# Gate and up weights as the stationary operand, fetched per tile into two buffers

## The chip, the cores and the metric

One core of a Trainium2 chip. The metric is the device time of one execution in microseconds, as the median of several runs. TensorE does matmuls and transposes, VectorE and ScalarE read its results in PSUM, GpSimd does elementwise work and issues some transfers, SyncE (SP) issues most transfers. All run from their own instruction streams, in order, and meet at semaphores.

## The reference

Two transformer-like layers on 8192 rows (32 sequences of 256) of 128 columns. Each layer adds an attention branch and a feed-forward branch to its input. The change is in the second layer, whose two branches are

```
attention, per sequence, 16 heads of 8 columns:
    scores = q k^T / sqrt(8) * decay(distance);  softmax;  times v;  output projection
mixture of 8 experts, 2 per row, hidden width 512:
    g = x Wgate[e]^T;  u = x Wup[e]^T;  h = g * sigmoid(g) * u
    out += weight(row, e) * (h Wdown[e]^T)
```

All of it is in float32; the attention scores are made from bf16 parts that add up to the float32 operands.

## The kernel before

**Stages.** The first layer takes up to about 540 us. A routing stage follows: it picks two experts per row and gives each row a place in a list that is sorted by expert and padded so that each tile of 128 rows has one expert; `table` holds, for each of the tiles, the first row and the column of its expert's weights. The last stage runs attention and experts together.

**Batches.** The last stage handles 32 sequences, one per batch `n`. A batch has 16 slots (`UNITS`), one per head. In each slot TensorE makes the scores of a head (L1391) and turns those of an earlier head (L1352); VectorE scales them and takes the maximum (L1619), GpSimd or ScalarE subtracts, ScalarE takes the exponential (L1460); every fourth slot the values are multiplied (L1360). The first 5 batches (`FREE`) have attention alone, the next 23 (`MB`) also 6 expert tiles each (`TPB`), the last 4 (`LAST`) gather the experts' results instead.

**The order inside a batch** is written out by hand. `SLOT_OPS` puts the projections of the next batch and the output of the last in slots, `TILE_OPS` the expert operations: `gu` of tiles 0 to 5 in slots 0, 3, 5, 8, 10 and 12; `hT` in 2, 5, 7, 10, 12 and 14; `yx` in 4, 6, 9, 11, 13 and 15. Each engine walks the same slots.

**An expert tile.** `gu` (L1329): the tile's turned rows in `yx` are the stationary operand, and the gate and up weights in `wgm` and `wum` move, 512 columns each, into one of two G banks and the one U bank. The two tensors hold all 8 experts; they are loaded in the routing stage (L942) and the tile's column `col` picks the expert. ScalarE takes tanh of the gate (L1451), VectorE makes h in `hh` with two instructions (L1547, L1549). h has rows in partitions, so `hT` (L1334) turns it with four transposes and ScalarE copies it to `hT` (L1455). `yx` multiplies by the down weights (L1339, four matmuls) and turns the rows of a later tile (L1343) from `xr`; VectorE copies both to `yx` (L1555). GpSimd loads `xr` (L1249) and SP stores the result rows (L1259).

**SP's stream.** In each batch SP waits for the first scores, then does `stack(n + 1)`: it waits until the bf16 parts of q and k of the next batch are ready (`parts_done`, which VectorE marks in slot 5), writes 384 KB of parts to DRAM (L1265), waits for that, and issues twelve copies of 64 KB that lay the parts over the partitions of `qst` and `kst`, 8 rows each (L1270). Then it stores the six tiles' result rows as they come. TensorE waits for `stacked` at the start of the next batch.

**The last batches** gather result rows by indirect transfers (L1716) into places that lie in the memory of `wgm` and `wum`.

Of the kernel before, what the change touches and what calls it, by code (L numbers as in the profile page):

```python
# [8 lines left out]
ALU = mybir.AluOpType  # L9
# [3 lines left out]
P = 128  # L13
# [27 lines left out]
def build(nc, h, w_lr_t, att, wf_t, ln_gamma, ln_beta, w_gate_up, w_down, w_qkv_t, qk_bias, v_bias,  # L41
# [14 lines left out]
    with ctx:  # L56
# [25 lines left out]
        DUMMY = NE * RG  # L82
        wgm = sb("wgm", [P, NE * HID])
        wum = sb("wum", [P, NE * HID])
        wdm = sb("wdm", [P, NE * HID])
# [846 lines left out]
        with nc.Block() as block:  # L932
            @block.sync
            def _(sp):
                for dst, src in ((wqkv[:, :], w_qkv_t), (wo[:, :], w_out_t), (qkb[:, :], qk_bias),
                                 (vb[:, :], v_bias.broadcast_to((P, D))), (ob[:, :], out_bias.broadcast_to((P, D))),
                                 (wgt[:, :], wg_t), (bgb[:, :], bg.broadcast_to((P, NE))),
                                 (dd[:, :], distance_decay.broadcast_to((P, 1)))):
                    sp.dma_start(dst, src).then_inc(w1_loaded[0], 16)
                for dst, src in ((wgm, w_gate_t), (wum, w_up_t), (wdm, w_down_t)):  # L940
                    flat = src.rearrange("p e n -> p (e n)") if len(src.shape) == 3 else src.rearrange("p e c n -> p (e c n)")
                    sp.dma_start(dst[:, :], flat).then_inc(w1_loaded[1], 16)  # L942
                sp.wait_ge(zeroed, 1)
                sp.dma_start(x_rows[DUMMY:DUMMY + P, :], zero_tile).then_inc(w1_loaded[1], 16)
                sp.wait_ge(w1_loaded[0], 128)
                sp.wait_ge(w1_loaded[1], 64)

# [196 lines left out]
        TILE_OPS = {}  # L1144
        for op, slots in (("hT", (2, 5, 7, 10, 12, 14)), ("gu", (0, 3, 5, 8, 10, 12)), ("yx", (4, 6, 9, 11, 13, 15))):
            for i, s in enumerate(slots):
                TILE_OPS.setdefault(s, []).append((op, i))
# [35 lines left out]
        xr = [sbm(f"xr{i}", [P, D]) for i in range(NX)]  # L1183
        hh = sbm("hh", [P, HID])
        hT = sbm("hT", [P, HID])
        yx = [sbm(f"yx{i}", [P, 2 * D]) for i in range(TPB)]
# [5 lines left out]
        gu_full, tanh_done, h_done = sem("m_gu"), sem("m_tanh"), sem("m_h")  # L1192
        hT_full, hT_copied, yx_full, yx_copied = sem("m_hT"), sem("m_hT_copied"), sem("m_yx"), sem("m_yx_copied")
        dve_passed, pool_passed, sp_passed = sem("m_dve_passed"), sem("m_pool_passed"), sem("m_sp_passed")
# [4 lines left out]
        x_in, y_out = [sem(f"m_x_in{i}") for i in range(NX)], [sem(f"m_y_out{i}") for i in range(TPB)]  # L1199
        scattered = sem("m_scattered")  # L1200
        va_ones, stack_zeroed = sem("m_va_ones"), sem("m_stack_zeroed")

        GB = 7
        GPB = 2 * GB
        assert GPB * LAST + 2 * LAST == NT and GB * D <= NE * HID
        g1 = [wgm[:, i * D:(i + 1) * D] for i in range(GB)]
        g2 = [wum[:, i * D:(i + 1) * D] for i in range(GB)]
        gathered = [sem(f"gathered{i}") for i in range(GB)]
# [46 lines left out]
        with nc.Block() as block:  # L1255
            @block.sync
            def _(sp):
# [3 lines left out]
                def stack(k, j):  # L1261
# [6 lines left out]
                    for r, (a, b) in enumerate(PAIRS):  # L1268
                        for s, dst, part in ((0, qst[j], a), (1, kst[j], b)):
                            sp.dma_start(dst[r * HD1:(r + 1) * HD1, :].rearrange("d (h n) -> d h n", n=S),  # L1270
                                         parts_dram[j].rearrange("(h d) a s n -> a s d h n", d=HD1)[part, s])\
                              .then_inc(stacked, 16)

                def body(n, j, kind):
                    tiles = kind == MOE
                    sp.wait_ge(scores, n * UNITS + 1)
                    sp.sem_inc(sp_passed, 1)
                    stack(n + 1, 1 - j)
                    if tiles:
                        for i in range(TPB):  # L1280
                            t = tile(n, i)
                            sp.wait_ge(yx_copied, t + 3)
                            sp.sem_inc(sp_passed, 1)
                            store_rows(i, t)
                    if kind == GATHER:
                        t = (n - NB + LAST) * GPB
                        store_out(t, t + GPB)
# [10 lines left out]
                stack(0, 0)  # L1298
                batches(sp, body, lambda: None, lambda: None, unroll=True)
                store_out(NT - 2 * LAST, NT)  # L1300
# [7 lines left out]
            def _(pe):  # L1308
# [13 lines left out]

                def op_expert(op, i, n, j, col):

                    t, G_BANK = tile(n, i), g_bank(i, j)
                    if op == "gu":
                        pe.wait_ge(yx_copied, t + 1)
                        for b, w in ((G_BANK, wgm), (U_BANK, wum)):
                            mm = pe.matmul(b[:, :], yx[(i - 2) % TPB][:, D:2 * D], w[:, bass.ds(col, HID)], start=True, stop=True)  # L1329
                        mm.then_inc(gu_full, 1)  # L1330
                    elif op == "hT":
                        pe.wait_ge(h_done, t + 1)
                        for c in range(HC):
                            mm = pe.transpose(G_BANK[:, c * P:(c + 1) * P], hh[:, c * P:(c + 1) * P], ident[:, :])  # L1334
                        mm.then_inc(hT_full, 1)
                    else:
                        pe.wait_ge(hT_copied, t + 1)
                        for c in range(HC):
                            mm = pe.matmul(G_BANK[:, 0:D], hT[:, c * P:(c + 1) * P], wdm[:, bass.ds(col + c * D, D)],  # L1339
                                           start=(c == 0), stop=(c == HC - 1))  # L1340

                        pe.wait_ge(x_in[(i + 2) % NX], (n - FREE) * 32 + ((i + 2) // NX + 1) * 16)
                        mm = pe.transpose(G_BANK[:, D:2 * D], xr[(i + 2) % NX][:, :], ident[:, :])  # L1343
                        mm.then_inc(yx_full, 1)
# [38 lines left out]
                def body(n, j, kind):  # L1383
                    tiles = kind == MOE
                    first = isinstance(n, int) and n == 0
                    col = {}
                    pe.wait_ge(stacked, (n + 1) * 16 * 2 * len(PAIRS))
                    for s in range(UNITS):
# [15 lines left out]
                        for op, i in TILE_OPS.get(s, []) if tiles else []:  # L1404
                            if op == "gu":
                                col[i] = pe.value_load(table[0:1, bass.ds(TT + tile(n, i), 1)], min_val=0,
                                                       max_val=(NE - 1) * HID)
                            op_expert(op, i, n, j, col[i])

# [21 lines left out]
            def _(act):  # L1431
# [17 lines left out]
                def tanh(n, i, j):  # L1449
                    act.wait_ge(gu_full, tile(n, i) + 1)  # L1450
                    act.activation(hh[:, :], g_bank(i, j)[:, :], ACT.Tanh, scale=0.5).then_inc(tanh_done, 1)  # L1451

                def hidden_T(n, i, j):
                    act.wait_ge(hT_full, tile(n, i) + 1)
                    act.activation(hT[:, :], g_bank(i, j)[:, :], ACT.Copy).then_inc(hT_copied, 1)  # L1455

# [14 lines left out]
                def body(n, j, kind):  # L1471
                    tiles = kind == MOE
                    first = isinstance(n, int) and n == 0
                    for s in range(UNITS):
                        for op in SLOT_OPS.get((s - 1) % UNITS, []):
                            m = n if s else n - 1
                            if op[:2] in ("nT", "aT", "pv") and not (first and op in BEFORE):
                                evacuate(op, use(m, op))
                        for op, i in (TILE_OPS.get(s - 1, []) if tiles else []):
                            if op == "gu":  # L1480
                                tanh(n, i, j)
                            elif op == "hT":
                                hidden_T(n, i, j)
                        if s >= LAG or not first:
                            exp(n, s)
                        if not tiles:
                            subtract(n, s)
                        if s == 2:
                            split_a(n + 1)
                        if s == 4:  # L1490
                            split_b(n + 1)
# [17 lines left out]
            def _(dve):  # L1509
# [33 lines left out]
                def hidden(n, i, j):  # L1543

                    t = tile(n, i)
                    dve.wait_ge(tanh_done, t + 1)
                    dve.scalar_tensor_tensor(hh[:, :], hh[:, :], 1.0, g_bank(i, j)[:, :], ALU.add, ALU.mult).then_inc(h_half, 1)  # L1547
                    dve.wait_ge(h_half, t + 1)
                    dve.scalar_tensor_tensor(hh[:, :], hh[:, :], 0.5, U_BANK[:, :], ALU.mult, ALU.mult).then_inc(h_done, 1)  # L1549

# [112 lines left out]
            def _(pool):  # L1663
# [46 lines left out]
                for i in range(TPB):  # L1710
                    pool.wait_ge(y_out[i], MB * 16 + 16)
                for t in range(NT):
                    if t >= GB:
# [62 lines left out]
```

## Time and profile before

| | |
|---|---|
| median of 3 runs | 1953.91 us (1953.1 to 1955.56) |
| profiled execution, its time | 1954.75 us |
| its span, first to last instruction | 1952.9 us |
| mean granted TensorE clock | 0.888 |
| TensorE busy / VectorE / GpSimd / ScalarE | 1472.4 / 1340.8 / 981.6 / 879.3 us |
| moved by DMA | 91.44 MB |

Busy times are sums over the whole span; stages differ in which engine is full. A wait is told as the idle time before an instruction and what released it. The granted clock is 1.0 at 2.4 GHz and 0.5 at 1.2 GHz.

### The profile page before, as it was taken

The page shows a single profiled execution, that of the slowest core. Times are in us where ns is not written, and L with a number is a line of the kernel's source. Part 1 is how long each engine was busy: PE and PEld are TensorE (multiplying, and loading weights), DVE is VectorE, ACT ScalarE, POOL GpSimd, SP SyncE. Part 2 cuts the span into 40 slices and gives each one's busy share as a digit, 9 for nine tenths or more (in the row PEclk, how much of TensorE's full clock was granted, in tenths as well). Part 3 has the DMA queues.
Part 4 walks back from the last instruction along what each step waited for, and adds up shares of the span by engine and source line. Part 5 has one row for each costly group of instructions (what it writes and reads, how often), then busy time and mean ns, then how long its engine had stood idle before and what let it go on. Part 6 is the DMA issues. An engine that isn't in the chain of part 4 may idle for free.

```text
span 1952.9 us, 39264 instructions
## 1 busy us (share of the span) xinstructions
PE 1472.4 (75%) x9869; PEld 1049.2 (54%) x9870; DVE 1340.8 (69%) x4228; ACT 879.3 (45%) x1801; POOL 981.6 (50%) x1373
## 2 busy tenths in 40 slices
PE   2547466656672377599999999999999999997664
PEld 1436344444472245366666666666666666665443
DVE  7889799999847355366666666666666666665665
ACT  1431342424231378544444454444444444445664
POOL 1433366666600777644444444444444444446776
PEclk9778787878755699899999999999999999998877
DMA  3000000000030344322332223322223322234454
GB/s 107 0 0 0 1 0 0 0 0 0 1 139 0 79 89 94 76 42 50 53 53 45 44 40 55 53 47 46 40 52 52 51 46 42 48 52 68 102 111 97
DMA packets 105270, 91.44 MB, mean 47 GB/s; under 512 B 13392, under 2 KB 92048, under 8 KB 104832
## 3 DMA queue, kind: packets, MB, share of 16 engines
q1 hardware_dynamic: 92192, 64.15, 19.0%
q0 software_dynamic: 13024, 26.70, 5.2%
q8 instruction: 19, 0.31, 0.1%
q14 instruction: 35, 0.29, 0.1%
HBM read 55.60 MB, written 35.19 MB: 46 GB/s over the span
## 4 chain that ended last, share of the span: by engine, by line
PE 38%; POOL 9%; DVE 8%; issue 8%; DMA 3%; DVEq 1%; ACT 0%; POOLq 0%; ACTq 0%
PE bank L1329 13%; POOL moe_x_rows L1692 6%; PE bank L1352 5%; PE bank L1360 5%; PE bank L1339 5%; PE bank L1391 4%; PE bank L1334 3%; DVE sc L1619 3%; DMA wum<-moe_y_rows,back 2%; DVE hh L1547 2%; POOL wgm L1716 1%; DVE qk L1514 1%; POOL wum L1716 1%; PE bank L1319 1%; PE bank L1379 1%
## 5 line engine op out<-in xcount | busy, mean ns | idle before, releaser
L1619 DVE CUSTOM_DVE_ANT_0 sc<-bank,decay 128x256 f32<-128x256 f32 x1024 | 392.3, 421 | 381.9 <-PE bank L1391 365.6
L1672 POOL TENSOR_SCALAR sc<-sc,rmx 128x256 f32<-128x256 f32 x736 | 358.8, 498 | 452.0 <-DVE rmx L1619 449.1
L1460 ACT ACTIVATE pt<-bank 128x512 f32<-128x512 f32 x512 | 304.3, 594 | 246.0 <-PE bank L1352 231.6
L1352 PE MATMUL bank<-ident,sc 128*128 128x128 f32 x2048 | 321.7, 280 | 12.7 <-ACT sc L1467 12.5
L1352 PEld LDWEIGHTS bank<-ident,sc 128*128 128x128 f32 x2048 | 247.4, 144 | 32.4 <-ACT sc L1467 24.4
L1391 PE MATMUL bank<-kst,qst 96*128 96x256 bf16 x1024 | 203.2, 280 | 39.0 <-DMA kst<-qk_parts 34.7
L836 PE MATMUL bank<-wgu,f_xqT 128*128 128x352 f32 x256 | 116.3, 614 | 86.0 <-DVE f_hq L655 85.5
L1391 PEld LDWEIGHTS bank<-kst,qst 96*128 96x128 bf16 x1024 | 98.3, 100 | 148.3 <-issue 107.9
L1451 ACT ACTIVATE hh<-bank 128x512 f32<-128x512 f32 x138 | 82.7, 599 | 208.4 <-PE bank L1329 208.4
L1360 PE MATMUL bank<-pt,va 128*32 128x256 f32 x2048 | 143.6, 400 | 39.7 <-DVE qk L1514 26.4
L1329 PE MATMUL bank<-wgm,yx 128*128 x276 | 151.7, 631 | 15.3 <-DVE yx L1555 6.2
L1467 ACT ACTIVATE sc<-sc,rmx 128x256 f32<-128x256 f32 x288 | 130.1, 500 | 72.6 <-DVE rmx L1619 71.2
L1339 PE MATMUL bank<-wdm,hT 128*128 x1104 | 149.8, 279 | 0.0
L1692 POOL DMA_INDIRECT moe_x_rows<-y,slot x128 | 125.9, 983 | 41.7 <-issue 41.7
L1329 PE MATMUL bank<-wum,yx 128*128 x276 | 141.4, 594 | 0.0
L1339 PEld LDWEIGHTS bank<-wdm,hT 128*128 128x128 f32 x1104 | 133.9, 191 | 11.8 <-issue 9.5
L836 PEld LDWEIGHTS bank<-wgu,f_xqT 128*128 128x128 f32 x256 | 62.2, 255 | 123.7 <-issue 109.9
L1249 POOL DMA_DIRECT2D xr<-moe_x_rows x143 | 82.7, 578 | 62.3 <-issue 60.4
L783 ACT ACTIVATE f_sg<-bank 128x704 f32<-128x704 f32 x32 | 24.3, 758 | 194.4 <-PE bank L836 194.4
L1360 PEld LDWEIGHTS bank<-pt,va 128*32 128x32 f32 x2048 | 55.3, 112 | 88.3 <-ACT pt L1460 29.2
L1549 DVE SCALAR_TENSOR_TENSOR hh<-hh,bank 128x512 f32<-128x512 f32 x138 | 94.8, 687 | 4.8
L1547 DVE SCALAR_TENSOR_TENSOR hh<-hh,bank 128x512 f32<-128x512 f32 x138 | 94.2, 683 | 0.0
(257 smaller groups left out, 2759.5 us busy)
## 6 DMA issues: line engine op xcount, KB each, us to landing
qk_parts<-qkp SPq DMA_DIRECT2D x33, 384.0 KB
qst<-qk_parts SPq DMA_DIRECT2D x198, 64.0 KB
kst<-qk_parts SPq DMA_DIRECT2D x198, 64.0 KB
xr<-moe_x_rows POOLq DMA_DIRECT2D x143, 64.0 KB, 2.1
moe_y_rows<-yx SPq DMA_DIRECT2D x138, 64.0 KB, 4.1
out_dram<-x SPq DMA_DIRECT2D x4, 896.0 KB
wgm<-in_w_gate_t_dram SPq DMA_DIRECT2D x1, 2048.0 KB, 9.3
wum<-in_w_up_t_dram SPq DMA_DIRECT2D x1, 2048.0 KB, 14.9
```

The costliest lines, as they stand in the source:

```text
L836: mm = pe.matmul(bank[2 * g + k][:, 0:FI], xqT[j][:, k * P:(k + 1) * P], wgu[:, g * FI:(g + 1) * FI], start=True, stop=True)
L1329: mm = pe.matmul(b[:, :], yx[(i - 2) % TPB][:, D:2 * D], w[:, bass.ds(col, HID)], start=True, stop=True)
L1339: mm = pe.matmul(G_BANK[:, 0:D], hT[:, c * P:(c + 1) * P], wdm[:, bass.ds(col + c * D, D)], start=(c == 0), stop=(c == HC - 1))
L1352: mm = pe.transpose(T_BANK[u % 2][:, c * S + i * P:c * S + (i + 1) * P], sc[u % 4][:, i * S + c * P:i * S + (c + 1) * P], ident[:, :])
L1360: mm = pe.matmul(misc[i * VW:(i + 1) * VW, 0:S], va[j][:, (c * H1 + g * HG + i) * VW:(c * H1 + g * HG + i + 1) * VW], pt[(g % 2) * HG + i] ...
L1391: mm = pe.matmul(S_BANK[s % 2][:, i * S:(i + 1) * S], qst[j][:, s * S + i * P:s * S + (i + 1) * P], kst[j][:, s * S:(s + 1) * S], start=Tr ...
L1460: act.activation(pt[u % (2 * HG)][:, :], T_BANK[u % 2][:, :], ACT.Exp, scale=-1.0).then_inc(exped, 1)
L1467: ins = act.activation(sc[s % 4][:, i * S:(i + 1) * S], sc[s % 4][:, i * S:(i + 1) * S], ACT.Identity, scale=-1.0, bias=rmx[:, q:q + 1])
L1547: dve.scalar_tensor_tensor(hh[:, :], hh[:, :], 1.0, g_bank(i, j)[:, :], ALU.add, ALU.mult).then_inc(h_half, 1)
L1619: ins = dve.tensor_tensor_reduce(sc[s % 4][:, i * S:(i + 1) * S], S_BANK[s % 2][:, i * S:(i + 1) * S], decay[:, i * S:(i + 1) * S], 1.0, - ...
L1672: ins = pool.tensor_scalar(sc[s % 4][:, i * S:(i + 1) * S], sc[s % 4][:, i * S:(i + 1) * S], -1.0, rmx[:, q:q + 1], ALU.mult, ALU.add)
L1692: pool.indirect_dma_start(x_rows[:, :], bass.IndirectOffsetOnAxis(ap=s[:, t:t + 1], axis=0), y[:, t * D:(t + 1) * D], None).then_inc(scatt ...
```

## The change

The gate and up weights are no longer kept on the core. Two buffers `wst` of 128 x 1024 hold the gate and up weights of one tile each; SP loads them from DRAM, at the tile's column of `table`, once the gate and up matmuls of the tile two before have read the buffer. In `gu` the weights are the stationary operand, in blocks of 128 columns, and the turned rows move, 128 columns each; the results come out with the hidden dimension in partitions. `hh` is then what the down matmuls need, so the four transposes and ScalarE's copy go, and `hh` gets two buffers. `gu` also waits for `h_done` of the tile before, since the U bank is shared, and for the load. In SP's stream the loads of tiles 2 and 3 stand ahead of `stack`, that of tile 4 right behind it, the others between the row stores. The gathers of the last batches use `wst`, after the last loads have landed.

```
-        for op, slots in (("hT", (2, 5, 7, 10, 12, 14)), ("gu", (0, 3, 5, 8, 10, 12)), ("yx", (4, 6, 9, 11, 13, 15))):
+        for op, slots in (("gu", (0, 3, 5, 8, 10, 12)), ("yx", (4, 6, 9, 11, 13, 15))):
...
-                for dst, src in ((wgm, w_gate_t), (wum, w_up_t), (wdm, w_down_t)):
...
+                sp.dma_start(wdm[:, :], w_down_t.rearrange("p e c n -> p (e c n)")).then_inc(w1_loaded[1], 16)
...
-        hh = sbm("hh", [P, HID])
-        hT = sbm("hT", [P, HID])
+        hh = [sbm(f"hh{i}", [P, HID]) for i in range(2)]
+        wst = [sbm(f"wst{i}", [P, 2 * HID]) for i in range(2)]
...
+                def load_weights(k, t):
+
+                    col = sp.value_load(table[0:1, bass.ds(TT + t, 1)], min_val=0, max_val=(NE - 1) * HID)
+                    for g, w in enumerate((w_gate_t, w_up_t)):
+                        sp.dma_start(wst[k][:, g * HID:(g + 1) * HID], w.rearrange("p e n -> p (e n)")[:, bass.ds(col, HID)])\
+                          .then_inc(w_in[k], 16)
+
+                def weights_after(n, i):
+                    t = tile(n, i)
+                    sp.wait_ge(gu_full, t + 1)
+                    sp.sem_inc(sp_passed, 1)
+                    load_weights(i % 2, t + 2)
+
+                def rows_after(n, i):
+                    t = tile(n, i)
+                    sp.wait_ge(yx_copied, t + 3)
+                    sp.sem_inc(sp_passed, 1)
+                    store_rows(i, t)
+
                 def body(n, j, kind):
                     tiles = kind == MOE
+                    if tiles:
+                        for i in (0, 1):
+                            weights_after(n, i)
                     sp.wait_ge(scores, n * UNITS + 1)
                     sp.sem_inc(sp_passed, 1)
                     stack(n + 1, 1 - j)
                     if tiles:
-                        for i in range(TPB):
-                            t = tile(n, i)
-                            sp.wait_ge(yx_copied, t + 3)
-                            sp.sem_inc(sp_passed, 1)
-                            store_rows(i, t)
+                        for op, i in ((0, 2), (1, 0), (0, 3), (1, 1), (1, 2), (0, 4), (0, 5), (1, 3), (1, 4), (1, 5)):
+                            (rows_after if op else weights_after)(n, i)
...
                     if op == "gu":
                         pe.wait_ge(yx_copied, t + 1)
-                        for b, w in ((G_BANK, wgm), (U_BANK, wum)):
-                            mm = pe.matmul(b[:, :], yx[(i - 2) % TPB][:, D:2 * D], w[:, bass.ds(col, HID)], start=True, stop=True)
+                        if not (isinstance(t, int) and t == 0):
+                            pe.wait_ge(h_done, t)
+                        pe.wait_ge(w_in[i % 2], (n - FREE) * (TPB // 2 * 32) + (i // 2 + 1) * 32)
+                        for g, b in enumerate((G_BANK, U_BANK)):
+                            for c in range(HC):
+                                o = g * HID + c * P
+                                mm = pe.matmul(b[:, c * P:(c + 1) * P], wst[i % 2][:, o:o + P], yx[(i - 2) % TPB][:, D:2 * D],
+                                               start=True, stop=True)
                         mm.then_inc(gu_full, 1)
-                    elif op == "hT":
+                    else:
+                        col = pe.value_load(table[0:1, bass.ds(TT + t, 1)], min_val=0, max_val=(NE - 1) * HID)
                         pe.wait_ge(h_done, t + 1)
                         for c in range(HC):
-                            mm = pe.transpose(G_BANK[:, c * P:(c + 1) * P], hh[:, c * P:(c + 1) * P], ident[:, :])
-                        mm.then_inc(hT_full, 1)
-                    else:
-                        pe.wait_ge(hT_copied, t + 1)
-                        for c in range(HC):
-                            mm = pe.matmul(G_BANK[:, 0:D], hT[:, c * P:(c + 1) * P], wdm[:, bass.ds(col + c * D, D)],
+                            mm = pe.matmul(G_BANK[:, 0:D], hh[i % 2][:, c * P:(c + 1) * P], wdm[:, bass.ds(col + c * D, D)],
                                            start=(c == 0), stop=(c == HC - 1))
...
                     act.wait_ge(gu_full, tile(n, i) + 1)
-                    act.activation(hh[:, :], g_bank(i, j)[:, :], ACT.Tanh, scale=0.5).then_inc(tanh_done, 1)
-
-                def hidden_T(n, i, j):
-                    act.wait_ge(hT_full, tile(n, i) + 1)
-                    act.activation(hT[:, :], g_bank(i, j)[:, :], ACT.Copy).then_inc(hT_copied, 1)
+                    act.activation(hh[i % 2][:, :], g_bank(i, j)[:, :], ACT.Tanh, scale=0.5).then_inc(tanh_done, 1)
...
+                pool.wait_ge(weights_landed, 1)
```

## Rows read from the trace of the kernel before

**Rows 1.** The page, its first section: engines' busy time over the whole span.

```profile
PE 1472.4 (75%) x9869; PEld 1049.2 (54%) x9870; DVE 1340.8 (69%) x4228; ACT 879.3 (45%) x1801; POOL 981.6 (50%) x1373
```

**Rows 2.** Expert stage: window, PE, PEld, DVE, ACT, POOL busy, PEclk, DMA share, GB/s.

```profile
828.00:1775.00 947.00, 894.97 (x6581) 633.81 (x6581) 609.86 (x2253) 462.04 (x829) 438.32 (x875) 1.00 0.29 48
```

**Rows 3.** TensorE's waits in the expert stage: total us, times, longest.

```profile
PE bank L1360 <- DVE qk L1514: 25.1, 23, 1.1
...
PE bank L1329 <- DVE yx L1555: 6.2, 22, 0.3
```

**Rows 4.** SP's timeline, two batches of the expert stage: start, us, instruction.

```profile
884.37 0.33 SPq L1265 DMA_DIRECT2D qk_parts<-qkp  x1
...
892.44 4.12 SPq L1259 DMA_DIRECT2D moe_y_rows<-yx  x3
...
1419.03 0.33 SPq L1265 DMA_DIRECT2D qk_parts<-qkp  x1
...
1425.42 0.70 SPq L1270 DMA_DIRECT2D kst<-qk_parts  x1
1426.48 19.27 SPq L1259 DMA_DIRECT2D moe_y_rows<-yx  x6
1460.18 0.33 SPq L1265 DMA_DIRECT2D qk_parts<-qkp  x1
```

**Rows 5.** Landings of row stores: those at 892.44 and 1426.48, then all.

```profile
moe_y_rows<-yx SPq DMA_DIRECT2D x1, 64.0 KB, 9.3
...
moe_y_rows<-yx SPq DMA_DIRECT2D x1, 64.0 KB, 10.8
...
DMA to landing us min/median/max: 1.5/3.0/11.5
```

**Rows 6.** TensorE's timeline, slots 8 to 12 of one batch.

```profile
1428.04 1.06 PE L1339 MATMUL bank<-wdm,hT 128*128 x8
1428.94 0.27 PE L1343 MATMUL bank<-ident,xr 128*128 128x128 f32 x1
...
1430.80 0.66 PE L1334 MATMUL bank<-ident,hh 128*128 128x128 f32 x4
1431.29 1.02 PE L1329 MATMUL bank<-wgm,yx 128*128 x2
...
1433.01 0.38 PE L1391 MATMUL bank<-kst,qst 96*128 96x256 bf16 x2
...
1436.72 1.12 PE L1329 MATMUL bank<-wgm,yx 128*128 x2 [0.29 <-DVE yx L1555]
```

**Rows 7.** Groups of instructions by line: count, busy us, mean ns of one.

```profile
L1339 PEld LDWEIGHTS bank<-wdm,hT 128*128 128x128 f32 x1104 | 133.9, 191 | 11.8 <-issue 9.5
...
L1455 ACT ACTIVATE hT<-bank 128x512 f32<-128x512 f32 x138 | 82.7, 599 | 22.5 <-PE bank L1334 18.5
```

**Rows 8.** Windows of 2 us around the stack copies, columns as in rows 2.

```profile
1422.00:1424.00 2.00, 2.00 (x20) 1.98 (x20) 1.63 (x5) 0.56 (x2) 0.53 (x2) 1.00 0.49 78
...
1428.00:1430.00 2.00, 2.00 (x21) 1.76 (x23) 1.97 (x6) 0.87 (x3) 1.01 (x3) 1.00 0.75 90
...
1438.00:1440.00 2.00, 2.00 (x16) 1.55 (x15) 0.86 (x5) 1.20 (x2) 0.88 (x2) 1.00 0.00 0
```

**Rows 9.** DMA in the first 60 us, the input's load: GB/s in 40 slices.

```profile
GB/s 0 89 241 179 336 284 296 291 291 292 287 289 289 269 35 0 0 0 0 0 0 0 0 0 0 0 0 0 0 0 0 0 0 0 0 0 0 0 0 0
DMA packets 3713, 5.20 MB, mean 87 GB/s; under 512 B 192, under 2 KB 1664, under 8 KB 3712
```

**Rows 10.** TensorE's timeline behind two waits for the stack, in the first batches.

```profile
664.23 0.61 PE L1391 MATMUL bank<-kst,qst 96*128 96x256 bf16 x2 [20.32 <-DMA kst<-qk_parts]
...
669.40 1.06 PE L1352 MATMUL bank<-ident,sc 128*128 128x128 f32 x4
...
694.53 0.60 PE L1391 MATMUL bank<-kst,qst 96*128 96x256 bf16 x2 [4.56 <-DMA kst<-qk_parts]
...
698.72 0.38 PE L1391 MATMUL bank<-kst,qst 96*128 96x256 bf16 x2
```

More of the change, by code:

```diff
@@ L82, in build @@
         DUMMY = NE * RG
-        wgm = sb("wgm", [P, NE * HID])
-        wum = sb("wum", [P, NE * HID])
         wdm = sb("wdm", [P, NE * HID])
@@ L939, in _ @@
                     sp.dma_start(dst, src).then_inc(w1_loaded[0], 16)
-                for dst, src in ((wgm, w_gate_t), (wum, w_up_t), (wdm, w_down_t)):
-                    flat = src.rearrange("p e n -> p (e n)") if len(src.shape) == 3 else src.rearrange("p e c n -> p (e c n)")
-                    sp.dma_start(dst[:, :], flat).then_inc(w1_loaded[1], 16)
+                sp.dma_start(wdm[:, :], w_down_t.rearrange("p e c n -> p (e c n)")).then_inc(w1_loaded[1], 16)
                 sp.wait_ge(zeroed, 1)
@@ L945, in _ @@
                 sp.wait_ge(w1_loaded[0], 128)
-                sp.wait_ge(w1_loaded[1], 64)
+                sp.wait_ge(w1_loaded[1], 32)
             @block.gpsimd
@@ L1192, in build @@
         gu_full, tanh_done, h_done = sem("m_gu"), sem("m_tanh"), sem("m_h")
-        hT_full, hT_copied, yx_full, yx_copied = sem("m_hT"), sem("m_hT_copied"), sem("m_yx"), sem("m_yx_copied")
+        yx_full, yx_copied = sem("m_yx"), sem("m_yx_copied")
+        w_in = [sem(f"m_w_in{i}") for i in range(2)]
         dve_passed, pool_passed, sp_passed = sem("m_dve_passed"), sem("m_pool_passed"), sem("m_sp_passed")
@@ L1199, in build @@
         x_in, y_out = [sem(f"m_x_in{i}") for i in range(NX)], [sem(f"m_y_out{i}") for i in range(TPB)]
-        scattered = sem("m_scattered")
+        scattered, weights_landed = sem("m_scattered"), sem("m_weights_landed")
         va_ones, stack_zeroed = sem("m_va_ones"), sem("m_stack_zeroed")
@@ L1204, in build @@
         GPB = 2 * GB
-        assert GPB * LAST + 2 * LAST == NT and GB * D <= NE * HID
-        g1 = [wgm[:, i * D:(i + 1) * D] for i in range(GB)]
-        g2 = [wum[:, i * D:(i + 1) * D] for i in range(GB)]
+        assert GPB * LAST + 2 * LAST == NT and GB * D <= 2 * HID and TPB % 2 == 0
+        g1 = [wst[0][:, i * D:(i + 1) * D] for i in range(GB)]
+        g2 = [wst[1][:, i * D:(i + 1) * D] for i in range(GB)]
         gathered = [sem(f"gathered{i}") for i in range(GB)]
@@ L1298, in _, with first_weights, last_weights @@
                 stack(0, 0)
-                batches(sp, body, lambda: None, lambda: None, unroll=True)
+                def first_weights():
+                    for i in range(2):
+                        load_weights(i, i)
+                def last_weights():
+                    for i in range(2):
+                        sp.wait_ge(w_in[i], (MB * TPB // 2 + 1) * 32)
+                    sp.sem_inc(weights_landed, 1)
+                batches(sp, body, first_weights, last_weights, unroll=True)
                 store_out(NT - 2 * LAST, NT)
@@ L1321, in op_prepare, with op_expert @@
                     mm.then_inc(misc_full, 1)
-                def op_expert(op, i, n, j, col):
+                def op_expert(op, i, n, j):
                     t, G_BANK = tile(n, i), g_bank(i, j)
@@ L1385, in body @@
                     first = isinstance(n, int) and n == 0
-                    col = {}
                     pe.wait_ge(stacked, (n + 1) * 16 * 2 * len(PAIRS))
@@ L1404, in body @@
                         for op, i in TILE_OPS.get(s, []) if tiles else []:
[L1405 to L1408, printed above, removed]
+                            op_expert(op, i, n, j)
                 def first_tiles():
@@ L1481, in body @@
                                 tanh(n, i, j)
-                            elif op == "hT":
-                                hidden_T(n, i, j)
                         if s >= LAG or not first:
@@ L1546, in hidden @@
                     dve.wait_ge(tanh_done, t + 1)
-                    dve.scalar_tensor_tensor(hh[:, :], hh[:, :], 1.0, g_bank(i, j)[:, :], ALU.add, ALU.mult).then_inc(h_half, 1)
+                    dve.scalar_tensor_tensor(hh[i % 2][:, :], hh[i % 2][:, :], 1.0, g_bank(i, j)[:, :], ALU.add, ALU.mult).then_inc(h_half, 1)
                     dve.wait_ge(h_half, t + 1)
-                    dve.scalar_tensor_tensor(hh[:, :], hh[:, :], 0.5, U_BANK[:, :], ALU.mult, ALU.mult).then_inc(h_done, 1)
+                    dve.scalar_tensor_tensor(hh[i % 2][:, :], hh[i % 2][:, :], 0.5, U_BANK[:, :], ALU.mult, ALU.mult).then_inc(h_done, 1)
                 def yx_copy(n, i, j):
```

## The prediction

> **What bounds the kernel now.** I read the page first [rows 1]: TensorE is the busiest engine, but its average hides stages. The expert stage is found by the gate and up matmuls of L1329, 828 to 1775 us; its window [rows 2] has TensorE busy 894.97 of 947 us at full granted clock, VectorE 609.86, ScalarE 462.04, GpSimd 438.32. So in these 23 batches TensorE sets the pace. Its waits there [rows 3] are small, 25.1 us for VectorE's qk and 6.2 us for its yx the most that bear on this; L1391 isn't among those that wait for a transfer. Then SP's own timeline [rows 4]: parts are written at 1419.03, the last of twelve stack copies is issued at 1425.42, the first row store follows at 1426.48, and the next parts write stands at 1460.18: one batch takes 41.15 us. Last the landings [rows 5]: a store that SP issues right behind the twelve copies lands after 9.3 to 10.8 us, against 1.5 us for the fastest.
>
> **What the change takes off TensorE.** The four transposes of the middle rows (L1334) take from 1430.80 to the next instruction at 1431.29, 0.49 us [rows 6]. Six per batch would be 2.9 us. One set is worth nothing: at slot 12 the gate matmul behind the transposes, at 1436.72, has waited 0.29 us for yx, which VectorE copies [rows 6]. If nothing else stood in the way, I would count 5 x 0.49 = 2.45 us a batch.
>
> **What it adds on TensorE.** Gate and up now have eight weight loads and eight matmuls of 128 columns; the trace counts each f32 matmul as two instructions, so 16 pairs. The four down matmuls are 8 such pairs and take 1428.04 to 1428.94, 0.90 us, 0.112 per pair [rows 6]. 16 pairs make 1.80 us. The two matmuls of 512 columns took 1431.29 to 1433.01, 1.72 us. I add 0.08 us per tile; the bound below is zero, the bound above is every weight load exposed at its mean of 191 ns [rows 7], 3.06 us per tile. Since the down matmuls have the same shapes and types and keep the shorter spacing, I take that. The extra wait of gate for h_done of the tile before replaces the wait that L1334 did one slot earlier or in the same slot, so it costs nothing. ScalarE loses 138 copies of 0.60 us [rows 7], but isn't the bound. The 4 MB of loads that go from the routing stage lay beside other work; nothing there is counted.
>
> **The new loads.** Each tile takes 2 x 256 KB, issued by SP in program order. The loads of tiles 2 and 3 are issued ahead of the stack and have two slots and more; tile 4's is the one that matters. Its load is `weights_after(n, 2)`, and SP reaches it only behind `stack(n + 1)`, although gate of tile 2 (slot 5) has long read the buffer. So it is issued where today the first row store is, 1426.48 - 1419.03 = 7.45 us after the parts write. It is wanted by gate of tile 4 at slot 10, which starts today at 1431.29, 12.26 us after the parts write; with the transposes of tiles 2 and 3 gone (2 x 0.49) and two gates slower by 0.08, 11.4 us.
>
> When does it land? Today's first store behind the stack lands at 892.44 + 9.3 - 884.37 = 17.4 us and at 1426.48 + 10.8 - 1419.03 = 18.25 us after the parts write [rows 4, 5]; mean 17.8. The DMA engines are busy at a share of 0.49 as the stack starts, 0.75 in its middle, and 0.00 once it is through [rows 8]. The load stands in the same queue at the same place and carries 512 KB where the store carried 64. Rows of 2 KB move at about 290 GB/s when the input is loaded, where 2048 of the 3712 packets are of that size [rows 9]: 1.8 us against 0.2 us. I set its landing at 17.8 + 1.6, less 0.2 as no completion in DRAM is awaited: 19.2 us. Bounds: 17.4, the fastest store, and 21, the slowest with the load taking twice as long.
> The Trainium skill, DMA: Bandwidth & Descriptors, section Queues, rings and completion order, says that each DMA engine consumes a queue's descriptors in ring order, and that a copy whose slowest dimension is 8 runs on 8 engines, one of 128 partitions on 16. By that rule half of the weights could land early and the semaphore would still wait for the eight engines that hold the stack; the trace agrees with the share of 0.49. The same page has a fit for GpSimd-issued DMAs of 2.0 us plus size over 436 GB/s; by it 512 KB takes 3.2 us instead of 1.8, and the sum below would be 32 us higher.
>
> So TensorE, which takes instructions in order, stops at gate of tile 4 for 19.2 - 11.4 = 7.8 us in every batch. Behind it in TensorE's queue stand the scores of slot 11, so VectorE, GpSimd and ScalarE run dry too. SP isn't delayed further: tile 5's load follows in the queue and lands some 2 us later, before slot 12 needs it; those of the next batch's tiles 0 and 1 have six slots and more, of 41.15 / 16 = 2.6 us each.
>
> **The clock.** After a wait of 4.56 us for the stack at 694.53 the pair of score matmuls takes 0.60 us, which is half clock (1.2 GHz), and by 698.72 such a pair takes 0.38 (2.4 GHz): up to 4.2 us. After 20.32 us of waiting the slow time goes from 664.23 to past 669.40, where four transposes still take 1.06 us: 5.2 us and more [rows 10]. Part of the first stretch may have been fast already. Thus some 3 to 5.5 us at half speed in dense work, which lose 1.5 to 2.8 us. I take 2.0 per batch; bounds 1.0 and 3.3.
> The Trainium skill, TensorE: Matmul & The Clock Gate, section The HAM clock gate, says that idle time drops the array to 1.2 GHz and activity brings it back; the trace agrees. By that rule the stall costs more than its length; without it the sum would be 46 us lower.
>
> **The sum.** From gate of tile 4 to the next parts write is today 41.15 - 12.26 = 28.9 us. In that stretch go the transposes of tiles 5 and 0 (2 x 0.49; those of tile 4 are the set that is worth nothing, those of tile 1 stand behind the work that frees the parts), and four gates grow by 0.08 each: 28.2. With 19.2 and 2.0 a batch takes 49.4 us, 8.25 more than 41.15. Times 23 is 190 us. The savings ahead of slot 10 are lost in the stall. Against the profiled execution of 1954.75 us (span 1952.9) that is 2145; the median, 1953.91, lies 0.8 below: 2144.
>
> **Rivals.** First, the load is not held by the stack, as it is on other engines or its larger rows pass quickly: it must land within 11.4 - 7.45 = 4.0 us of issue. Then TensorE keeps 2.45 less 6 x 0.08, 2.0 us a batch, and the time is 1954 - 23 x 2.0 = 1908; it ends on the other side. For it: half of the engines are free at the stack's start. Against: 9.3 and 10.8 us of the stores, and these need all their engines just as the load does. The switch is sharp, for any landing past 11.4 + 2.0 = 13.4 us after the parts write eats the saving.
> Second, a heavier stall: the clock stays at half for most of the dense work behind it (4 us lost, not 2), or the load of tile 3, 512 KB issued behind gate of tile 1 (slot 3), delays the parts write of slot 5 and so the stack by up to its own 1.8 us. 2144 + 46, and up to 41 more: 2190 to 2231.
> Third, the weight loads lie open: 1.26 us more for each of the four gates outside the stall, 23 x 5.0 = 116 us, 2260. Against it stand the 0.112 us of L1339.
> Fourth, a stall just as long as the saving, which leaves the time; it takes a landing at 13.4 us and nothing in the rows puts it there.
>
> **How the numbers follow.** Stall as computed 0.76, heavier 0.12, open weight loads 0.03, no stall 0.07, balance 0.02. The likeliest gives 2144. The range comes from the bounds: shortest 27.4 (all three sets of transposes count, gates cost nothing more) + 17.4 + 1.0 = 45.8, 4.65 x 23 = 107, 2061; longest 28.9 + 21 + 3.3 = 53.2, 277, 2231. Both ends together are unlikely, so 2070 to 2215 for 8 in 10. What a measurement of this kernel can tell from no change is about 0.2%. Faster by more: 0.07; within: 0.01; slower by more: 0.92.
>
> **What the profile after would show.** Right: the waits of TensorE have a new first row, the gate line for DMA of the weight buffer, 23 times about 7.8 us; granted clock in the expert stage below 1.00; parts writes some 49 us apart; weight loads of tile 4 landing some 12 us after issue, those at the start of a batch within 4; gate and up of a tile 1.8 us at full clock. Wrong: no such wait and parts writes 38 to 39 us apart (first rival), or gates of 3 us (third). The forecast breaks if a load behind the stack lands much sooner than a store does there.

## The result, and the profile after

| | median | range | |
|---|---|---|---|
| before | 1954.47 us | 1953.1 to 1955.56 | 4 runs |
| after | 2142.28 us | 2138.66 to 2143.58 | 4 runs |

The ratio is 1.0958, 95% interval 1.0939 to 1.0977: the change makes the kernel 188 us slower. The forecast was 2144 us. The profiled span went from 1952.9 to 2141.9 us, 189 us more.

TensorE's waits in the expert stage of the kernel after (total us, times, longest), those that answer to [rows 3]:

```profile
PE bank L1359 <- DMA wst<-in_w_up_t_dram: 195.3, 23, 10.7
...
PE bank L1387 <- DVE qk L1531: 25.1, 23, 1.1
```

A new first row: gate and up now stand at L1359, and they wait for the weights 23 times, once a batch, 8.5 us each. The other row is what it was. The expert stage as one window, columns as in [rows 2]:

```profile
828.00:1965.00 1137.00, 885.04 (x7687) 773.00 (x7686) 609.28 (x2257) 379.83 (x692) 435.91 (x874) 0.90 0.47 104
```

It is 190 us longer than the 947 us of before. TensorE is busy for 885 us against 895 although part of it is at half clock, VectorE for as long as before, ScalarE for 82 us less, and the granted clock is 0.90.

SP's timeline of one batch, to be held against [rows 4]:

```profile
1043.00 0.33 SPq L1262 DMA_DIRECT2D qk_parts<-qkp  x1
1045.40 0.33 SPq L1267 DMA_DIRECT2D qst<-qk_parts  x1
...
1049.39 0.66 SPq L1267 DMA_DIRECT2D kst<-qk_parts  x1
1051.19 0.46 SPq L1275 DMA_DIRECT2D wst<-in_w_gate_t_dram  x1
1051.76 0.52 SPq L1275 DMA_DIRECT2D wst<-in_w_up_t_dram  x1
1052.55 0.38 SPq L1256 DMA_DIRECT2D moe_y_rows<-yx  x1
...
1092.06 0.33 SPq L1262 DMA_DIRECT2D qk_parts<-qkp  x1
```

The landings of the two loads at 1051.19 and 1051.76, and then of two issued at 1031.85 and 1032.31, well ahead of a stack:

```profile
wst<-in_w_gate_t_dram SPq DMA_DIRECT2D x1, 256.0 KB, 5.7
wst<-in_w_up_t_dram SPq DMA_DIRECT2D x1, 256.0 KB, 10.2
...
wst<-in_w_gate_t_dram SPq DMA_DIRECT2D x1, 256.0 KB, 2.9
wst<-in_w_up_t_dram SPq DMA_DIRECT2D x1, 256.0 KB, 3.1
```

The two transfers of a load count on one semaphore, 16 times each, and this view gives the first the time of the 16th count and the second that of the 32nd. So 10.2 us tells when both had landed, and 5.7 us is not the landing of the gate weights by themselves; the same load takes 3.1 us or 10.2 us. The single counts stand in the same trace. In this batch the stack's last count comes at 1060.80. Sixteen counts of the load come from 1054.13 to 1056.91, the other sixteen from 1061.03 to 1061.98. In all 23 batches the first half of the counts is complete 3.2 to 5.0 us ahead of the stack's last one, and the second half begins between 0.3 us ahead of it and 0.5 us behind it and ends 1.0 to 1.3 us behind it. So the load isn't late as a whole: half of it lands early, and the other half follows the stack.

TensorE in that batch, slots 8 to 12, as in [rows 6]:

```profile
1048.55 1.95 PE L1359 MATMUL bank<-yx,wst 128*128 128x128 f32 x16
1050.34 0.38 PE L1417 MATMUL bank<-kst,qst 96*128 96x256 bf16 x2
...
1052.76 1.07 PE L1387 MATMUL bank<-pt,va 128*32 128x256 f32 x16
1062.03 3.78 PE L1359 MATMUL bank<-yx,wst 128*128 128x128 f32 x16 [8.20 <-DMA wst<-in_w_up_t_dram]
1065.60 0.64 PE L1417 MATMUL bank<-kst,qst 96*128 96x256 bf16 x2
...
1069.36 2.05 PE L1359 MATMUL bank<-yx,wst 128*128 128x128 f32 x16 [0.55 <-DVE yx L1572]
```

Gate and up of tile 3 take 1048.55 to 1050.34, 1.79 us. Those of tile 4 wait 8.20 us, start 19.03 us after the parts write and then take 3.57 us, since the clock has fallen. Windows over the wait and what follows:

```profile
1054.00:1056.00 2.00, 0.00 (x0) 0.00 (x0) 0.07 (x2) 0.28 (x1) 1.31 (x3) 1.00 1.22 152
1056.00:1058.00 2.00, 0.00 (x0) 0.00 (x0) 0.00 (x0) 0.00 (x0) 0.20 (x1) 0.60 1.15 141
1058.00:1060.00 2.00, 0.00 (x0) 0.00 (x0) 0.00 (x0) 0.00 (x0) 0.00 (x0) 0.50 0.91 116
1060.00:1062.00 2.00, 0.00 (x0) 0.00 (x0) 0.00 (x0) 0.00 (x0) 0.00 (x0) 0.50 0.53 183
1062.00:1064.00 2.00, 1.97 (x9) 1.97 (x10) 0.00 (x0) 0.00 (x0) 0.00 (x0) 0.50 0.36 128
1064.00:1066.00 2.00, 2.00 (x11) 1.88 (x11) 0.00 (x0) 0.15 (x1) 0.00 (x0) 0.50 0.00 0
1066.00:1068.00 2.00, 2.00 (x18) 1.99 (x17) 1.50 (x6) 1.04 (x2) 0.54 (x2) 0.84 0.11 39
```

VectorE, ScalarE and GpSimd end what they have, and from 1058 on all engines are empty. The share of the DMA engines is 1.22 and 1.15 at first (I take a share above 1 to be packets that overlap in time), and 0.53 at the end, when the stack is through. The clock falls to 0.5 and stays there until some 4 us behind the wait.

### The profile page after: what moved, and what is told of

Read it like the earlier page. It is cut to its first block, busy times and chain, and to the rows that moved or that the text cites. A ratio compares the mean times of both kernels' runs of the same rounds, so it can differ in the third digit from the quotient of the medians.

```text
span 2141.9 us, 42699 instructions
## 1 busy us (share of the span) xinstructions
PE 1460.8 (68%) x10973; PEld 1187.2 (55%) x10974; DVE 1338.6 (62%) x4228; ACT 796.0 (37%) x1663; POOL 978.3 (46%) x1373
## 4 chain that ended last, share of the span: by engine, by line
PE 24%; DMA 15%; POOL 9%; issue 8%; DVE 8%; SPq 5%; DVEq 0%; ACT 0%; POOLq 0%; ACTq 0%
PE bank L1359 11%; DMA wst<-in_w_up_t_dram 11%; POOL moe_x_rows L1709 6%; SPq L1267 4%; PE bank L1379 3%; PE bank L1366 3%; DVE sc L1636 3%; POOL wst L1734 3%; PE bank L1417 3%; PE bank L1387 3%; DMA qk_parts<-qkp 2%; DMA wst<-moe_y_rows,back 2%; DVE hh L1564 2%; DVE qk L1531 1%; SPq L1273 1%
## 5 line engine op out<-in xcount | busy, mean ns | idle before, releaser
L1359 PE MATMUL bank<-yx,wst 128*128 128x128 f32 x2208 | 316.3, 304 | 207.3 <-DMA wst<-in_w_up_t_dram 195.3
L1359 PEld LDWEIGHTS bank<-yx,wst 128*128 128x128 f32 x2208 | 295.6, 216 | 228.7 <-DMA wst<-in_w_up_t_dram 195.2
L1379 PE MATMUL bank<-ident,sc 128*128 128x128 f32 x2048 | 326.3, 283 | 14.9 <-ACT sc L1486 14.5
L1379 PEld LDWEIGHTS bank<-ident,sc 128*128 128x128 f32 x2048 | 252.1, 146 | 35.1 <-ACT sc L1486 25.7
L1417 PE MATMUL bank<-kst,qst 96*128 96x256 bf16 x1024 | 207.5, 285 | 38.7 <-DMA kst<-qk_parts 33.3
L1366 PE MATMUL bank<-wdm,hh 128*128 x1104 | 152.2, 281 | 8.6 <-issue 8.6
L1366 PEld LDWEIGHTS bank<-wdm,hh 128*128 128x128 f32 x1104 | 136.5, 195 | 23.4 <-issue 23.4
L1734 POOL DMA_INDIRECT wst<-moe_y_rows,back x128 | 124.8, 975 | 46.3 <-issue 35.0
L1566 DVE SCALAR_TENSOR_TENSOR hh<-hh,bank 128x512 f32<-128x512 f32 x138 | 94.8, 687 | 4.8
```

Source lines behind the costliest of these rows:

```text
L1359: mm = pe.matmul(b[:, c * P:(c + 1) * P], wst[i % 2][:, o:o + P], yx[(i - 2) % TPB][:, D:2 * D], start=True, stop=True)
L1366: mm = pe.matmul(G_BANK[:, 0:D], hh[i % 2][:, c * P:(c + 1) * P], wdm[:, bass.ds(col + c * D, D)], start=(c == 0), stop=(c == HC - 1))
L1379: mm = pe.transpose(T_BANK[u % 2][:, c * S + i * P:c * S + (i + 1) * P], sc[u % 4][:, i * S + c * P:i * S + (c + 1) * P], ident[:, :])
L1417: mm = pe.matmul(S_BANK[s % 2][:, i * S:(i + 1) * S], qst[j][:, s * S + i * P:s * S + (i + 1) * P], kst[j][:, s * S:(s + 1) * S], start=Tr ...
L1734: pool.indirect_dma_start(g[t % GB], None, y_rows[:, :], bass.IndirectOffsetOnAxis(ap=s[:, t:t + 1], axis=0)).then_inc(gathered[t % GB], 16)
```

## The experiments

All were timed beside the kernel before, which had a median of 1953.9 to 1954.3 us beside them. The theory has three parts: TensorE itself gains; the weights of tile 4 land with the end of the stack; the idle time costs half clock on top.

### TensorE's part alone

```
-                        for i in (0, 1):
-                            weights_after(n, i)
...
-                        pe.wait_ge(w_in[i % 2], (n - FREE) * (TPB // 2 * 32) + (i // 2 + 1) * 32)
...
-                                mm = pe.matmul(b[:, c * P:(c + 1) * P], wst[i % 2][:, o:o + P], yx[(i - 2) % TPB][:, D:2 * D],
+                                mm = pe.matmul(b[:, c * P:(c + 1) * P], wfix[:, o:o + P], yx[(i - 2) % TPB][:, D:2 * D],
```

> TensorE's part of the change alone: gate and up weights stay on the core and nothing is fetched per tile. [...] Theory: 0.49 us less per tile for the transposes, 0.08 more for the weight loads, one set hidden: 2.0 to 2.3 us a batch, 1900 to 1908 us. Rival (eight weight loads per tile cost more than the transposes gave): 1954 us or more.

All loads of `wst` are gone from SP, and `wfix` holds expert 0's gate and up weights for every tile: the run leaves out the choice of the expert.

Measured: 1901.54 us, ratio 0.9729 (0.9713 to 0.9745). Parts writes stand 38.9 us apart on average, 2.2 us less than before. Its expert stage with TensorE at full clock throughout:

```profile
828.00:1722.00 894.00, 831.07 (x7672) 722.38 (x7671) 608.02 (x2251) 378.29 (x688) 434.62 (x871) 1.00 0.31 51
```

The weights as stationary operand are a gain of 53 us; open weight loads are out.

### The same with all loads, for which nobody waits

```
+                    sp.wait_ge(w_in[i % 2], (n - FREE) * (TPB // 2 * 32) + (i // 2 + 1) * 32)
+                    sp.sem_inc(sp_passed, 1)
                     load_weights(i % 2, t + 2)
```

> The kernel with expert 0's weights kept on the core, and all weight loads of the changed kernel issued by SP at their places, but no matmul waits for them or reads them (SP waits for the load before the last ahead of reusing a buffer). It leaves out the choice of the expert. Theory (the loads cost only by their landing): within 10 us of the same kernel without the loads. Rival (traffic costs by itself): 30 us or more above it, with TensorE waiting for stacked operands or for rows.

Measured: 1903.41 us (0.9716 to 0.9748 of before), 1.9 us above the kernel without the loads. Its runs span 1898.23 to 1903.79 us, those of the other 1900.01 to 1902.37. 73 MB of added traffic costs next to nothing by itself. The stack does end later with it, 18.2 us after the parts write in the median batch against 17.7, but nobody waits for it that early.

### Six buffers

```
-        wst = [sbm(f"wst{i}", [P, 2 * HID]) for i in range(2)]
+        wst = [sbm(f"wst{i}", [P, 2 * HID]) for i in range(TPB)]
...
-                    load_weights(i % 2, t + 2)
+                    load_weights(i, t + TPB)
```

> The changed kernel with six weight buffers in place of two: the load issued after gate of tile i is for the same tile of the next batch, so no load has to land within a batch; transfers, their number and their order on SP stay. Theory (only the landing of tile 4's load behind the stack costs): the 23 waits of 8.5 us and the half clock behind them go, a batch takes 49.06 - 8.2 - 2.1 = 38.8 us, 1900 us in all, below the kernel before. Rival (72 MB of extra traffic slows the stack, the rows or TensorE by itself): 1930 us or more, with longer waits for other transfers.

Measured: 1904.42 us, ratio 0.9745 (0.9729 to 0.9761). In the expert stage TensorE waits for no weights at all; its first rows are

```profile
PE bank L1387 <- DVE qk L1531: 25.4, 24, 1.1
PE bank L1359 <- DVE yx L1572: 18.6, 23, 0.8
```

It fetches four loads more than the changed kernel (144 against 140), in the same places of SP's stream, and is 238 us faster. What costs is when a load is wanted.

### Half of the stack

```
-                    for r, (a, b) in enumerate(PAIRS):
+                    for r, (a, b) in enumerate(PAIRS[:3]):
```

> The changed kernel with 6 of the 12 stack copies; it leaves out half of the part products of the attention scores, the matmuls keep their size. Theory (tile 4's load lands when the stack is drained): six copies less take 2.2 us of issuing and 7 to 8 us of draining, the load lands some 12 us after the parts write, the wait shrinks from 8.5 to about 1 us, about 1930 us. Rival (the load's own transfer takes some 10 us): the wait stays near 8 us from 2 us earlier on, 2100 us.

Measured: 1934.62 us, ratio 0.9899 (0.9883 to 0.9916). One batch:

```profile
1092.24 0.33 SPq L1262 DMA_DIRECT2D qk_parts<-qkp  x1
...
1098.04 0.38 SPq L1275 DMA_DIRECT2D wst<-in_w_gate_t_dram  x1
```

```profile
1104.50 2.05 PE L1359 MATMUL bank<-yx,wst 128*128 128x128 f32 x16 [1.44 <-DMA wst<-in_w_up_t_dram]
```

The load is issued 2.4 us sooner and its gate starts 12.3 us after the parts write, not 19.03. So the load landed 6.8 us sooner and was itself faster: the stack in front of it is what it waits for. In the median batch the stack ends 11.1 us after the parts write, and the load 1.1 us behind it, as in the changed kernel. A wait of 1.44 us doesn't bring the clock down either: the gate behind it takes its 2.05 us.

### Tile 4's load ahead of the stack

```
-                        for i in (0, 1):
+                        for i in (0, 1, 2):
                             weights_after(n, i)
...
-                        for op, i in ((0, 2), (1, 0), (0, 3), (1, 1), (1, 2), (0, 4), (0, 5), (1, 3), (1, 4), (1, 5)):
+                        for op, i in ((1, 0), (0, 3), (1, 1), (1, 2), (0, 4), (0, 5), (1, 3), (1, 4), (1, 5)):
```

> The changed kernel with one change of order on SP: tile 4's load stands ahead of the stack, not behind it. Theory (position in SP's stream): the wait leaves gate of tile 4 and a smaller one appears at gate of tile 5, whose load is now the first behind the stack: it lands some 21 us after the point where the parts are ready, wanted at 16.6, so 4 to 5 us of wait and 1.5 of half clock, 45.3 us a batch, about 2056 us. Rival (any load in flight beside the stack is slow, wherever it stands): gate of tile 4 still waits, 2100 us or more.

Measured: 2113.42 us, ratio 1.0825 (1.0783 to 1.0867). The time lies where the rival had it, above 2100 us, but the wait lies where the theory had it: the theory's place was right and its size wrong.

```profile
1279.96 0.33 SPq L1262 DMA_DIRECT2D qk_parts<-qkp  x1
1283.58 0.33 SPq L1267 DMA_DIRECT2D qst<-qk_parts  x1
...
1291.01 0.36 SPq L1275 DMA_DIRECT2D wst<-in_w_gate_t_dram  x1
1291.46 0.38 SPq L1275 DMA_DIRECT2D wst<-in_w_up_t_dram  x1
```

```profile
1282.78 1.95 PE L1359 MATMUL bank<-yx,wst 128*128 128x128 f32 x16
1287.98 2.05 PE L1359 MATMUL bank<-yx,wst 128*128 128x128 f32 x16
1300.81 3.47 PE L1359 MATMUL bank<-yx,wst 128*128 128x128 f32 x16 [8.23 <-DMA wst<-in_w_up_t_dram]
```

Gate of tile 4, at 1287.98, no longer waits, and its load landed within 3.3 us. Tile 5's is now the one behind the stack; its gate starts 20.85 us after the parts write, having waited 8.23 us. I had expected 4 to 5, from a landing at 21 and a gate that is wanted at 16.6. The landing was right: the first stack copy comes 3.62 us after the parts write and not 2.40, since the parts now share the DMA engines with the load, as I read it, and the load lands 20.7 us after the parts write. The gate was wanted at 12.6, as 20.85 less 8.23 shows. The parts write here waits for gate of tile 2, so it stands later in the batch and all gates come sooner after it: tile 4's at 8.0 us and not 10.8. This order doesn't rescue two buffers. One that holds the stack itself back until tile 5's load is out was not tried.

### The loads on another queue

```
                     act.activation(hh[i % 2][:, :], g_bank(i, j)[:, :], ACT.Tanh, scale=0.5).then_inc(tanh_done, 1)
+                    load_weights(i % 2, tile(n, i) + 2)
```

> The changed kernel with its weight loads issued by ScalarE on its own queue, right behind the tanh of the tile that frees the buffer; SP keeps parts, stack and row stores. Tile 4's load is then issued some 3 us after the parts write, ahead of or among the stack copies, tile 5's in the middle of the stack. Theory A (the hold is the order within SP's queue): both land within 5 us of issue, no wait of TensorE above 1 us, 1900 to 1930 us, the upper end from ScalarE's 1.3 us of issuing per tile. Theory B (the DMA engines that carry the stack are full, whichever queue asks): tile 5's load lands only with the end of the stack, 2 to 3 us of wait at gate of tile 5, 1960 to 2000 us.

`load_weights` now stands in ScalarE's stream, and SP's calls of it are gone.

Measured: 2027.94 us, ratio 1.0387 (1.037 to 1.0404). TensorE's waits in the expert stage:

```profile
PE bank L1339 <- DMA wst<-in_w_up_t_dram: 91.2, 23, 5.3
```

The load of tile 5, on ScalarE's queue at 1242.52 and 1242.96, while SP issued its last stack copies:

```profile
wst<-in_w_gate_t_dram ACTq DMA_DIRECT2D x1, 256.0 KB, 4.8
wst<-in_w_up_t_dram ACTq DMA_DIRECT2D x1, 256.0 KB, 10.6
```

A load in a queue of its own took 10.6 us, 10.2 in the stack's. It lands at 1253.56, 19.4 us after that batch's parts write at 1234.12. So tile 5's load lands with the stack's end, as theory B has it, but the way there is another than in SP's queue. The second half of its counts begins 3.0 us ahead of the stack's last count in the median batch (2.5 to 4.8) and ends 0.3 us ahead of it, and the stack ends 19.9 us after the parts write, not 18.2. In a queue of its own the load isn't held until the stack is through: the two share the engines, and both end late. The load of tile 4, which ScalarE issued just ahead of the first copy, at 1236.21 and 1236.65, had landed at 1241.95, 12 us ahead of the stack's end. Each wait is 4.0 us on average, since ScalarE issues tile 4's load early and tile 5's is wanted later. The time is above B's 1960 to 2000; a batch takes 43.9 us on average against 38.9 without waits, of which the wait is 4.0. The other, about 1 us, is the half clock and what ScalarE loses, which I did not separate.

### TensorE kept busy through the wait

```
+        FILL = 36
...
+                        if i == 4:
+                            for _ in range(FILL):
+                                pe.matmul(U_BANK[:, 0:P], ident[:, :], ident[:, :], start=True, stop=True)
                         pe.wait_ge(w_in[i % 2], ...)
```

> The changed kernel with 36 float32 matmuls of the identity, some 8 us of work at full clock, ahead of the wait of tile 4's gate, so TensorE works through the wait; their result is overwritten. Theory (some 2.1 us per batch of the loss are half clock behind the wait): the granted clock of the expert stage goes from 0.90 to about 1.00, a batch from 49.06 to about 47 us, 2142 - 48 = 2094 us. Rival (the loss is the landing alone, or the pace behind the wait is set by other engines): 2142 us.

Measured: 2168.86 us, ratio 1.1099 (1.1081 to 1.1118), slower than the change, so the total missed. The batches tell why. I cut each at its parts write and at the start of tile 4's gate:

| | parts write to gate | gate to next parts write | batch |
|---|---|---|---|
| after, from 1043.00 | 19.03 | 30.03 | 49.06 |
| fill, from 1094.49 | 19.00 | 27.99 | 46.99 |
| fill, from 1141.48 | 19.55 | 32.66 | 52.21 |
| fill, from 1294.65 | 19.00 | 27.99 | 46.99 |
| fill, from 1341.64 | 22.17 | 33.98 | 56.15 |

In every second batch the stretch behind the gate is 27.99 to 28.12 us (11 batches), against a typical 30.0 in the changed kernel: 1.9 to 2.0 us are the half clock. The other twelve take 29.3 to 34.9 us, and ten of them hold an idle time of 2.9 to 3.4 us that no semaphore explains. TensorE's timeline and the instruction queue of this run, and that queue in the kernel after:

```profile
1061.08 2.05 PE L1363 MATMUL bank<-yx,wst 128*128 128x128 f32 x16 [1.69 <-DMA wst<-in_w_up_t_dram]
...
1077.98 0.60 PE L1421 MATMUL bank<-kst,qst 96*128 96x256 bf16 x2 [3.43 <-issue]
```

```profile
q8 instruction: 111, 1.82, 0.4%
```

```profile
q8 instruction: 20, 0.33, 0.1%
```

The loop's body holds two batches. In each of the ten standstills a packet of the instruction queue starts within 0.9 us of the stop, and another one just behind its end; the changed kernel has no such packet between 969 and 1968 us. So I read it as code that is fetched again in each turn of the loop: 3.4 us of standstill here, and the clock at half behind it (0.60 us for a pair of score matmuls).

### The same fill in fewer instructions

The edit is told against the run above.

```
-        FILL = 36
+        FILL = 9
...
-                                pe.matmul(U_BANK[:, 0:P], ident[:, :], ident[:, :], start=True, stop=True)
+                                pe.matmul(U_BANK[:, :], ident[:, :], decay[:, :], start=True, stop=True)
```

> The run with 36 filling matmuls had 47 us in about every second batch and 52 to 57 in the others, with 1.82 MB on the instruction queue against 0.33. Here the wait of tile 4's gate is filled by 9 float32 matmuls of 512 columns, 18 instructions and not 72, 7.7 us of work; their result is overwritten. Theory (half clock behind the wait costs some 2 us, and the fill of 72 instructions was spoilt by reloading code): every batch takes about 47 us, the instruction queue is back near 0.33 MB, 2094 us. Rival (the clock costs nothing, other engines set the pace): 2142 us.

Measured: 2194.62 us, ratio 1.122 (1.1198 to 1.1242). 18 matmul instructions more in a batch, each with its weight load, are still enough: 1.80 MB on the instruction queue, and an idle time of up to 4.2 us in every second batch from the third on. The total says nothing about the cost of the clock. Of the eleven in the places between, six again have 28.08 to 28.21 us behind the gate, the others 28.8 to 30.0. Their gates start later than in the change, in the six 19.6 to 22.5 us after the parts write, as the load lands later, which stays unexplained.

### Three buffers, and tile 5's load ahead of the stack

```
-        wst = [sbm(f"wst{i}", [P, 2 * HID]) for i in range(2)]
+        wst = [sbm(f"wst{i}", [P, 2 * HID]) for i in range(3)]
...
-                    load_weights(i % 2, t + 2)
+                    load_weights(i % 3, t + 3)
...
-                        for i in (0, 1):
+                        for i in (0, 1, 2):
                             weights_after(n, i)
```

> The changed kernel with three weight buffers and the load behind gate of tile 2 moved ahead of the stack: gate of tile i frees the buffer of tile i + 3, so the loads of tiles 4 and 5 are both issued ahead of the stack. Theory (a load costs only when it is issued beside or behind the stack and is wanted within some 19 us of the parts write): no wait for weights, the parts write 2 us later with slack for it, 1904 us as with six buffers. Rival (the stack, pushed back by 2 us and by the traffic, is late for the next batch): a wait for stacked operands appears, 1920 us or more.

Measured: 1905.11 us, ratio 0.9745 (0.973 to 0.9759), the same as six buffers. TensorE waits for weights once in the expert stage, 0.8 us in its first batch, and never for the stack; the stack has slack for the later parts write.

## Why the prediction was right

The time, the place of the wait and its reason are borne out. Several terms were off by some tenths of a microsecond, and in the landing two of them cancelled. Point by point:

- **TensorE sets the pace.** Shown: the saving of the TensorE part arrives, 53 us. I had put it at 2.0 us a batch and 1908 us; it is 2.2 us and 1901.54. The sum for that rival case was 6 us too high.
- **16 pairs of load and matmul take 1.80 us.** 1.79 us.
- **The load of tile 4 lands 19.2 us after the parts write.** Its gate starts at 19.03 us in the batch above and at 18.6 to 19.8 in 21 of the 23; the mean landing is 19.3. Part of this agreement is luck. I had added 1.8 us for the 512 KB, but the load ends only 1.1 us behind the stack, as half of it has landed by then. And I had left the stack where it was, but beside the loads it ends at 18.2 us in the median batch, not 17.6. The 0.2 us that I took off for a completion in DRAM stands in no row by itself. The load was also issued later than I said, at 8.2 us and not 7.45, which changes nothing while the stack decides.
- **The load is held as it stands in SP's queue behind the stack.** Shown for the kernel as changed: in every batch the second half of its counts begins within 0.5 us of the stack's last. The ring order that I took from the Trainium skill, DMA: Bandwidth & Descriptors, section Queues, rings and completion order, agrees with this trace. So does the number of engines, which that page states in its section Why a DMA increments its semaphore by 16 and not by 1: 16 counts of the load come early and 16 late. But the order in the queue isn't the only way to be late. In ScalarE's queue the load shares the engines with the stack and lands at 19.5 us on average. The rule of that page that bears on this (section Issuing engines are not separate DMA queues) is that transfers issued by different engines run on the same DMA engines. The trace agrees with it, 10.6 against 10.2 us.
- **The wait is 7.8 us.** 8.5 us on average. The gate is wanted 10.83 us after the parts write, not 11.4. This changes the row but not the time: what TensorE saves ahead of the stall only makes the stall longer.
- **Half clock costs 2.0 us a batch.** 1.9 to 2.0 us by the undisturbed batches of the filled kernel.
- **From the gate to the next parts write, 28.2 us at full clock.** 27.99 to 28.12 in those batches.
- **A batch takes 49.4 us.** 49.06 in the one shown, and 49.35 as a mean over the 21 from 843.09 to 1879.42. That is 8.20 more than 41.15, times 23 it is 189 us; the stage grew by 190.
- **Nothing else that TensorE waits for is delayed.** Shown by the 1.9 us between the kernels with and without unawaited loads.

## What to carry to other kernels

When a change replaces resident data by transfers, find the worst moment at which one of them is issued, and read its landing from a transfer that already stands there: the store behind the stack took 9.3 to 10.8 us from its issue, the load in its place 10.2, and a quiet load 3.1. If that one misses its use, the whole period of the loop becomes issue, landing and the rest, and every saving ahead of the wait is worth nothing. One more buffer with an order that fits turned 188 us of loss into 49 us of gain here.

## What the runs showed of the hardware

- Behind twelve copies of 64 KB in the same queue, half of a load's 32 counts came 3.2 to 5.0 us ahead of the copies' end, and the other half within 1.3 us behind it: 10.2 us for a load that takes 3.1 in quiet.
- A second hardware queue did not shield a load from copies that were already issued: 10.6 us. It took its share while they ran, and they ended at 19.9 us after the parts write and not 18.2.
- 73 MB more traffic, from 51 to 131 GB/s in the expert stage of the kernels without a wait, cost TensorE nothing measurable.
- 18 more matmul instructions a batch, in a loop of two batches, brought the instruction queue from 20 to 110 packets, with a standstill of 3 to 4 us in most turns.
